# Image rows in four rooms instead of two, and attention loops that mix two heads in one step

## The edit

The token stage gets four rooms for image rows (`ROOMS`), one for each image of two pairs; all waits on `xin` count by room. In `attend` the exponentials get four rooms (`PROBS`), `mix` takes two heads at a time and alternates between them within each half of the keys, the scores of batch n+2 go two per step through the whole of batch n, and the first attended batch starts after the scores of batch 1. For the second attention, the loads for `shifted`, for the values and for the final division are issued by GpSimd instead of SP. ScalarE loads the high parts of queries and keys one group earlier.

```diff
-        xin = sb("xin", [P, 2, 32, C])
+        xin = sb("xin", [P, ROOMS, 32, C])
...
-            with sp.Fori(0, B // 2) as i:
-                for u in range(2):
-
-                    sp.wait_ge(parts_done, 2 * i + u + 1)
-                    sp.dma_start(xin[:, u, :, :].rearrange("p j c -> p (j c)"),
-                                 x_v[bass.ds(2 * i + u, 1)].rearrange("a p f -> (a p) f")).then_inc(x_loaded[u], 16)
-                    sp.wait_ge(txt_done, 2 * i + u + 1)
+            with sp.Fori(0, B // ROOMS) as i:
+                for room in range(ROOMS):
+                    n, u = ROOMS * i + room, room % 2
+
+                    sp.wait_ge(parts_done, n + 1)
+                    sp.dma_start(xin[:, room, :, :].rearrange("p j c -> p (j c)"),
+                                 x_v[bass.ds(n, 1)].rearrange("a p f -> (a p) f")).then_inc(x_loaded[room], 16)
+                    sp.wait_ge(txt_done, n + 1)
...
-                    dve.wait_ge(x_loaded[u], 32 * i + 16 * pair + 16)
-
-                    dve.wait_ge(parts_done, n + 1)
-                    v = xin[:, u, :, :].rearrange("p (q r) c -> p q r c", r=8)
+                    dve.wait_ge(x_loaded[2 * pair + u], 16 * i + 16)
+
+                    dve.wait_ge(parts_done, n + 1 + ROOMS - SLOTS)
+                    v = xin[:, 2 * pair + u, :, :].rearrange("p (q r) c -> p q r c", r=8)
...
-        prob = sb("prob", [HALF, 2, 2, T])
+        prob = sb("prob", [HALF, PROBS, 2, T])
...
+        def load_t(eng, n):
+
+            if local:
+                return
+            u = n % 2
+            landed = t_first if n == 0 else t_loaded[u]
+            need(eng, shifted_ready, HEADS * (n - 1))
+            eng.wait_ge(t_built[u], 1)
+            g = groups[:, T * n:T * n + T].rearrange("(h k c) t -> k c h t", h=HEADS, k=2)
+            for half in range(2):
+                eng.dma_start(qt[u][LOW_AT:ROWS, half, :, :], low(0, n)).then_inc(landed, 16)
+                eng.dma_start(qt[u][HALF:MAX_AT, half, :, :], g[0, 0:7]).then_inc(landed, 16)
+            eng.dma_start(kt[u][LOW_AT:ROWS, :, :], low(1, n)).then_inc(landed, 16)
+            eng.dma_start(kt[u][HALF:MAX_AT, :, :], g[1, 0:7]).then_inc(landed, 16)
...
+                if n + 3 < B:
+                    load_s(n + 3)
+                if local:
+                    if n + 2 < B:
+                        load_v(sp, n + 2)
                 if n + 1 < B:
                     store_max(n + 1)
                 if n >= 1:
                     store_out(n - 1)
+                if local and n >= 2:
+                    load_final(sp, n - 2)
...
                 build(pool, 1)
+                for n in range(B):
+                    if n + 1 < B:
+                        load_t(pool, n + 1)
+                    if n + 2 < B:
+                        load_v(pool, n + 2)
+                    if n >= 2:
+                        load_final(pool, n - 2)
+                load_final(pool, B - 2)
+                load_final(pool, B - 1)
...
-            def mix(n, h):
-                if h == 0:
+            def mix(n, pair):
+
+                if pair == 0:
                     pe.wait_ge(v_copied, n + 1)
-                if h % 2 == 0:
-                    need(pe, o_copied, 4 * n + h // 2 + 1 - 2)
-                pe.wait_ge(exp_done, HEADS * n + h + 1)
-                to = pO[2 * HD * (h % 2):2 * HD * (h % 2) + 2 * HD, h // 2 % 2, 0:T]
+                need(pe, o_copied, 4 * n + pair + 1 - 2)
+                pe.wait_ge(exp_done, HEADS * n + 2 * pair + 2)
                 for half in range(2):
-                    last = pe.matmul(to, vrow[:, n % 2, half, h, :], prob[:, h % 2, half, :], start=(half == 0),
-                                     stop=(half == 1))
-                last.then_inc(weighted, 1)
+                    for h in (2 * pair, 2 * pair + 1):
+                        to = pO[2 * HD * (h % 2):2 * HD * (h % 2) + 2 * HD, pair % 2, 0:T]
+                        last = pe.matmul(to, vrow[:, n % 2, half, h, :], prob[:, h % PROBS, half, :], start=(half == 0),
+                                         stop=(half == 1), skip_group_check=True)
+                        if half == 1:
+                            last.then_inc(weighted, 1)
...
+            for h in range(6):
+                scores(1, h)
+            shifted(0, 0)
+            shifted(0, 1)
+            scores(1, 6)
+            scores(1, 7)
             for n in range(B):
                 more = n + 1 < B
-                shifted(n, 0)
-                for h in range(HEADS):
-                    if h + 1 < HEADS:
-                        shifted(n, h + 1)
-                    if more and h == 0:
+                after = n + 2 < B
+                for pair in range(HEADS // 2):
+                    if pair < 3:
+                        shifted(n, 2 * pair + 2)
+                        shifted(n, 2 * pair + 3)
+                    elif more:
+                        shifted(n + 1, 0)
+                        shifted(n + 1, 1)
+                    if more and pair == 0:
                         values(n + 1)
-                    first = 0 if n == 0 else 4
-                    if more and 2 * h + first < HEADS:
-                        scores(n + 1, first + 2 * h)
-                        scores(n + 1, first + 2 * h + 1)
-                    if more and 2 * h + first == HEADS:
+                    if more and pair == 2 and not local:
+                        own_spread(n + 1)
+                    mix(n, pair)
+                    if more and pair == 0:
                         maxima(n + 1)
-                    if more and h == 6 and not local:
-                        own_spread(n + 1)
-                    if n + 2 < B and h >= 6:
-                        scores(n + 2, 2 * h - 12)
-                        scores(n + 2, 2 * h - 11)
-                    mix(n, h)
+                    if after:
+                        scores(n + 2, 2 * pair)
+                        scores(n + 2, 2 * pair + 1)
...
-                need(act, weighted, HEADS * n + h + 1 - 2)
-                act.activation(prob[:, h % 2, :, :], pT[:, h % 2, 0:2 * T].rearrange("p (a t) -> p a t", a=2), ACT.Exp,
+                need(act, weighted, HEADS * n + h + 1 - PROBS)
...
+            for which in range(2):
+                load_a(act, which, 2 * GROUP, GROUP, range(8))
...
-                    if more and h == 1:
+                    if more and h == 3:
                         values(n + 1)
-                    if more and h == (4 if n == 0 else 2):
                         maxima(n + 1)
                     if n + 2 < B and h == 4 and local:
                         move(n + 2)
-                    if more and h == 6 and not local:
+                    if more and h == 7 and not local:
                         own_term(n + 1)
-                    ahead = n // GROUP + 2
+                    ahead = n // GROUP + 3
...
+                maxima(1, h)
+            if local:
+                by_head(2)
             for n in range(B):
-                more = n + 1 < B
-                if more:
-                    for h in range(0 if n == 0 else 4, HEADS):
-                        maxima(n + 1, h)
-                out(n, 0)
-                if local and n + 2 < B:
-                    by_head(n + 2)
-                out(n, 1)
-                if n >= 2:
-                    divide(n - 2)
-                out(n, 2)
-                if n + 2 < B:
-                    for h in range(4):
-                        maxima(n + 2, h)
-                out(n, 3)
+                for pair in range(HEADS // 2):
+                    out(n, pair)
+                    if n + 2 < B:
+                        maxima(n + 2, 2 * pair)
+                        maxima(n + 2, 2 * pair + 1)
+                    if pair == 1 and n >= 2:
+                        divide(n - 2)
+                    if pair == 3 and local and n + 3 < B:
+                        by_head(n + 3)
```

More of the change, by code:

```diff
@@ L486, in tokens @@
     PAIRS = B // 2
+    ROOMS = 2 * SLOTS
     with ExitStack() as ctx:
         sb, ps, sem = allocators(nc, ctx, "tok")
-        xin = sb("xin", [P, 2, 32, C])
+        xin = sb("xin", [P, ROOMS, 32, C])
         inner = sb("inner", [P, 2, 4, C])
@@ L498, in tokens @@
         pacc = ps("pacc", [P, 2, 512])
-        x_loaded = [sem(f"x_loaded{u}") for u in range(2)]
+        x_loaded = [sem(f"x_loaded{u}") for u in range(ROOMS)]
         txt_loaded = [sem(f"txt_loaded{u}") for u in range(2)]
@@ L516, in _ @@
         def _(sp):
-            with sp.Fori(0, B // 2) as i:
-                for u in range(2):
-                    sp.wait_ge(parts_done, 2 * i + u + 1)
-                    sp.dma_start(xin[:, u, :, :].rearrange("p j c -> p (j c)"),
-                                 x_v[bass.ds(2 * i + u, 1)].rearrange("a p f -> (a p) f")).then_inc(x_loaded[u], 16)
-                    sp.wait_ge(txt_done, 2 * i + u + 1)
+            with sp.Fori(0, B // ROOMS) as i:
[5 more added lines that the diff above has]
```

(104 more changed lines are left out.)

## What the kernel has to compute

```python
# x: (16, 64, 64, 128), txt: 128 tokens per image; tokens T = 64 + 128 = 192, 8 heads of 16
y = conv3x3_depthwise(x, conv_w) + conv_b
y = reduce_window(y, add, (1, 8, 8, 1), stride 8) / 64
h = concatenate([y.reshape(b, 64, C), txt], axis=1)

def L0_attn(x):                       # score loop 1
    qkv = x @ W_qkv + b_qkv
    w = einsum('btc,bsc->bts', q * scale, k * scale)
    w = softmax(w)
    return einsum('bts,bsc->btc', w, v)

def L1_lsh_attn(qk, v):               # score loop 2: only tokens of the same or the previous chunk
    dots = einsum('bcie,bcje->bcij', bq, bk) * D ** -0.5
    dots = where(self_mask, -50000.0, dots)
    return einsum('bcij,bcje->bcie', softmax(dots), bvv)
```

## The kernel as it stood

| what | before |
|---|---|
| measured time, median of 3 | 3379.04 us |
| the profiled execution's own time | 3379.61 us |
| its span in the profile | 3377.8 us |
| TensorE matmul busy | 1827.2 us (54%) |
| VectorE busy | 2037.0 us (60%) |
| ScalarE busy | 825.0 us (24%) |
| GpSimd busy | 594.2 us (18%) |
| mean granted TensorE clock | 0.748 |

### Its profile

How to read it: one execution, slowest core, us unless ns; L and a number is a source line. 1 busy time by engine, 2 the same in 40 slices (tenths; PEclk the granted TensorE clock), 3 DMA queues, 4 the chain that set the end, 5 groups by cost and what they waited for, 6 DMA issues and landing times. The chain is left out here.

```text
span 3377.8 us, 36616 instructions
## 1 busy us (share of the span) xinstructions
PE 1827.2 (54%) x9065; PEld 1213.6 (36%) x9065; DVE 2037.0 (60%) x5727; ACT 825.0 (24%) x1965; POOL 594.2 (18%) x671
## 2 busy tenths in 40 slices
PE   4757982954339988142762322222323775388760
PEld 4724551632226643041431212212222432266550
DVE  5745752335865652322339999999998136355652
ACT  1143431523003322110431120111212431133220
POOL 0002212031330000325000000000000004752516
PEclk6678996967559998575886666666666887699985
DMA  6535432101046613033118000000000110254432
GB/s 233 209 86 90 103 88 77 37 28 61 19 53 128 131 41 124 12 99 42 54 35 292 0 0 0 0 0 0 0 1 0 38 55 30 80 149 126 131 95 57
DMA packets 287679, 236.92 MB, mean 70 GB/s; under 512 B 71483, under 2 KB 264152, under 8 KB 285198
## 3 DMA queue, kind: packets, MB, share of 16 engines
q1 hardware_dynamic: 234254, 184.06, 18.7%
q10 hardware_dynamic: 39424, 24.41, 3.8%
q0 software_dynamic: 13824, 26.43, 3.1%
HBM read 145.14 MB, written 83.23 MB: 68 GB/s over the span
## 5 line engine op out<-in xcount | busy, mean ns | idle before, releaser
L1109 PE MATMUL a_pO<-a_prob,a_vrow 96*32 96x192 f32 x1024 | 214.6, 333 | 3.6 <-ACT a_prob L1177 3.5
L2076 PE MATMUL f3b_up<-f_w_up,f3b_xt 128*128 x540 | 180.7, 417 | 34.8 <-DVE f3b_xt L2129 27.7
L1218 DVE TENSOR_REDUCE a_peak<-a_pS 96x2 f32<-96x384 f32 x256 | 131.0, 550 | 113.6 <-PE a_pS L1068 60.1
L1177 ACT ACTIVATE a_prob<-a_pT 96x384 f32<-96x384 f32 x256 | 122.5, 486 | 186.0 <-PE a_pT L1098 176.2
L3668 POOL TENSOR_TENSOR hT<-f_y,hT 128x128 f32 (+1 forms) x24 | 10.9, 455 | 815.9 <-ACT f_y L3793 815.9
L2135 DVE TENSOR_TENSOR f3b_hidden<-f3b_up,f3b_first 128x128 f32<-128x128 f32 x270 | 78.7, 291 | 119.1 <-ACT f3b_first L2114 118.2
L2114 ACT ACTIVATE f3b_first<-f3b_up 128x128 f32<-128x128 f32 x270 | 75.0, 278 | 302.7 <-PE f3b_up L2076 298.9
L3820 DVE MATCH_REPLACE8 f_sel_proc<-f_top,f_sel_proc 128x256 f32<-128x256 f32 x360 | 144.8, 410 | 0.0
L3689 PE MATMUL f_turn<-cst,f_sel_proc 128*128 128x128 f32 x48 | 13.4, 434 | 229.6 <-DVE f_sel_proc L3847 229.6
L3813 DVE MAX8 f_top<-f_sel_proc 128x8 f32<-128x256 f32 x360 | 134.1, 415 | 0.0
L3689 PE MATMUL f_turn<-cst,f_sel_in 128*128 128x128 f32 x96 | 23.6, 427 | 197.4 <-DVE f_sel_in L3832 197.4
(11 more groups left out here) (605 smaller groups left out, 5231.5 us busy)
## 6 DMA issues: line engine op xcount, KB each, us to landing
tok_xin<-in_x_dram SPq DMA_DIRECT2D x16, 2048.0 KB
f_xs<-zeros SPq DMA_DIRECT2D x43, 512.0 KB, 4.7
f3b_x<-f_xs SPq DMA_DIRECT2D x270, 64.0 KB
f_ys<-f3b_y SPq DMA_DIRECT2D x270, 64.0 KB
a_qA<-parts ACTq DMA_DIRECT2D x112, 96.0 KB, 3.3
a_kA<-parts ACTq DMA_DIRECT2D x112, 96.0 KB, 3.1
a_final<-scratch SPq DMA_DIRECT2D x80, 96.0 KB, 2.1
scratch<-a_o SPq DMA_DIRECT2D x128, 48.0 KB, 2.7
```

What stands on the lines that cost most here:

```text
L1109: last = pe.matmul(to, vrow[:, n % 2, half, h, :], prob[:, h % 2, half, :], start=(half == 0), stop=(half == 1))
L1177: act.activation(prob[:, h % 2, :, :], pT[:, h % 2, 0:2 * T].rearrange("p (a t) -> p a t", a=2), ACT.Exp, scale=scale).then_inc(exp_done, 1)
L1218: dve.tensor_reduce(peak[:, n % 2, :, h], pS[:, h % 2, 0:2 * T].rearrange("p (a t) -> p a t", a=2), AX, ALU.max).then_inc(max_done, 1)
L2076: pe.matmul(up[:, b % 2, 0:2 * F], xt[:, b % 2, :], w_up[:, :, :, :].rearrange("p e k f -> p (e k f)")[:, bass.ds(e * (2 * F), 2 * F)], st ...
```

## Measured

The edit saved 1.1% of the run time.

The changed kernel takes 3342.68 us (median of 4 runs, 3339.99 to 3348.15) against 3381.58 us beside it: a ratio of 0.989, interval 0.9871 to 0.9909. That is faster by 38.9 us, less than half of the 81 us forecast (3379.04 to 3298), and 0.7 us outside the range of 3260 to 3342 us, which is less than the spread of the four runs. The profiled execution has a span of 3340.8 us, 37.0 us less than before.

The account below looks back on a forecast made before the run. The prediction took VectorE to bound the token stage and TensorE both score loops. Its terms, 27 + 25 + 32 = 84 us less a few us for batch 1's scores, gave 3298 us, range 3260 to 3342.

Parts of the forecast that it names:

- Token stage: Token stage, 36 to 156 us: four rooms let loads start two images earlier, returning about 27 of VectorE's 34.2 us wait.
- The turn between bf16 and fp32: Both score loops: one mix for two heads pays nearly 0.2 us once less per pair, 128 pairs, about 25 us.
- The overlap of two heads: Both score loops: alternating heads on different output partitions overlap in part, likelier than not, 0.25 us per pair, 32 us.
- the sum: Whole kernel: 27 + 25 + 32 = 84 us saved, less a few us, giving 3298 us.
- In both score loops TensorE sets the pace: Both score loops: TensorE is busy about 38.4 us of 40, against 28.0 and 24.2 on VectorE.
- VectorE's 28 of 40 us leaves room for that: Score loops: VectorE, busy 28 of 40 us, can absorb the heads' overlap gain, but not much more.
- The slow side: Second loop: GpSimd issues nine or ten loads per batch too slowly, 6 us more per batch, end near 3420 us.
- a few us for batch 1's scores: Score loops: batch 1's scores now stand ahead of the first shifted scores, costing a few us.
- The forecast of about 3325 us without the overlap: Whole kernel: if the two heads' passes don't overlap, the time is about 3325 us instead of 3298.

## Afterwards

### Why the prediction was partly right and wrong in its size

**Token stage: right, a little less.** The prediction was that VectorE would get back 27 of the 34.2 us it waited for image rows. With four rooms the wait is 9.3 us and the stage ends 24.8 us earlier. With this part alone the kernel took 3358.03 us beside 3378.05, 20.0 us less: 5.3 us are given back before the first score loop ends.

**The turn between bf16 and fp32: right.** It was priced at nearly 0.2 us, saved once per pair of heads. When both heads of a pair were made to write the same output partitions, the mix took 1.59 us from the last bf16 matmul before it to the next one after (1110.57 to 1112.16 us), against 2 x 0.94 us for two heads before; less one bf16 step of 0.09, the turn saved is 0.2 us.

**The overlap of two heads: right in kind, too small for a pair.** I gave it 0.25 us per pair, 32 us in all. A pair's mix takes 0.84 us, and 1.49 us with both heads on the same partitions, so the overlap is 0.65 us; the order of the heads within the pair doesn't matter (3341.28 us with one head after the other, 3342.68 us as changed). Turn and overlap together take 0.85 us off a pair. Of this, much was lost in waits: with the heads on the same partitions the kernel took 3371.54 us, so the overlap brought 28.9 us (24.8 if each kernel is taken against the kernel before beside it). That this is near the 32 us of the sum is luck: the overlap was priced at less than half of its 0.65 us per pair, and of the 83 us that 128 such pairs make, about a third arrived. The Trainium skill, page "TensorE: Matmul & The Clock Gate", section "Measured speedup vs the span model", gives 2.38 times for three column tiles. The trace agrees in kind, 1.49 / 0.84 = 1.8 times for two.

**The step that failed: "In both score loops TensorE sets the pace", with "VectorE's 28 of 40 us leaves room for that".** This judged VectorE by its share of busy time, and not by when in a batch it works. The sum gave both loops the same gain. The second gave 34.9 us (first to last output 188.7 to 153.8 us), and the first lost 21.0 us (from the token stage's end to its own, 310.6 to 331.6 us). The main cause of the small total is a block on VectorE in the first loop: the division stands in the middle of a batch, ahead of the maxima of the next scores, and its loads were moved behind four stores. It stood in the middle before as well, but the old program took no scores between heads 2 and 5 of a batch, so nobody waited for it. The new order takes scores in every step. TensorE runs out of score buffers: its matmuls waited 30.1 us for the maxima in this loop, where they had waited 0.7 us before. In one batch looked at closely it idles 1.81 us, and its granted clock is then 0.50 for some 6 us of the 13.75. Before, the clock was 1.00 from 300 to 460 us; now it was 0.69 to 0.76.

Two edits of order show it. With the division's loads issued ahead of the stores the kernel took 3319.11 us, 23.6 less. With the whole division also moved to the first step of a batch, where VectorE idled, it took 3283.65 us: the wait for the maxima was 0.5 us in the loop, the clock was 1.00 again and the stretch with the first loop 269.4 us, 41.2 us less than before. A batch went from 12.90 us before, and 14.2 us in the changed kernel, to 9.7 us; the 3.2 us below the kernel before are near four times the 0.85 us per pair. The whole kernel then beats the forecast of 3298 us by 14 us. So the mechanism foreseen was worth more than forecast, and its gain in the first loop was lost in a wait that the same change made.

**The second loop's 34.9 us came by another mix than the sum had.** With both heads on the same partitions, so with the turn saved and no overlap, this stretch already took 164.3 us, 24.4 less than before; the overlap added 10.5 us. The turn is worth 0.2 us for each of 64 pairs, 13 us of the 24.4. Part of the rest is a wait that the prediction put at nothing. Before, TensorE waited once a batch for VectorE's last work on the maxima (1060 to 1160 us):

```profile
L1080 PE MATMUL a_pM<-bf_ident,a_peak_parts 96*24 96x96 bf16 x14 | 1.8, 210 | 3.9 <-DVE a_peak_parts L1231 3.9
```

The new order takes the scores earlier, and this wait is 0.8 us in the changed kernel. Over both loops the new order without the overlap was no gain at all, since the first loop's loss outweighs the second's gain. With the token stage alone the kernel took 20.0 us less than the kernel before, and with the new order on the same partitions 14.1 us less (3371.54 beside 3385.66; VectorE's copies are 0.2 us longer in it). The sum had 25 us of gain there.

Why the loads issued first gave only part: in that kernel the division ran beside GpSimd's copies, and VectorE's last addition took 1.50 us instead of 0.36, so that TensorE still waited 1.53 us. The Trainium skill, page "SBUF — State Buffer", section "SBUF: two separate sides", holds that VectorE and GpSimd share a pair of ports as an exclusive lock, which a VectorE operation with two SBUF inputs meets against a GpSimd operation that reads SBUF. The trace agrees: the addition has two such inputs, started 0.3 us after a copy did (340.16 and 339.88 us), and ended 0.2 us after it. No run took the copy away alone.

**The slow side did not happen.** It was that GpSimd could not issue the second loop's loads fast enough. Its issues take 0.53 to 0.60 us each, ten per batch, 5.6 us of a batch of 11.6 us (eleven batches, 1049.17 to 1176.98 us by the starts of the division). The second loop has waits of its own (TensorE 1.75 us idle before 1087.37 us, clock 0.91 to 0.96). They stand before the shifted scores, which read what GpSimd's loads bring, so a late load is not ruled out; what ends them was not tried.

**Small losses.** The sum took off a few us for batch 1's scores standing ahead of the first shifted ones. The first exponential came 5.4 us later after the token stage than before (102.4 us for 97.0) and, in the second loop, 8.5 us later after the first loop's end (525.0 for 516.5). Between the first loop's end and the second's first output 5.5 us were added. Spreading the sixteen loads that ScalarE issues ahead of its first exponential over the first batch changed nothing (3343.73 us), so they don't explain it, and it stays open. The forecast of about 3325 us without the overlap does not follow from its own sum, which gives 3298 + 32 = 3330.

### What to carry to other kernels

When a change shortens the work of the engine that sets the pace, draw the other engines' work along one period of the new loop, not as a share of it: one block of 2.5 us (385.26 to 387.76 us) between a result and its consumer cost the first loop more than its whole gain on TensorE. Put work that nobody waits for (a division, a final sum) where its engine idles, and issue its loads a period ahead, not behind stores. A short wait of TensorE can have a second price in its clock, so look at the granted clock of each stretch. Removing about 2.5 us of waiting per batch shortened a batch by 4.5 us (14.2 to 9.7); the other 2 us, an estimate from these figures, are what the clock cost.

### What the runs showed that I had not expected

- Matmuls of 32 output columns on different output partitions overlap in fp32 in either order of issue: eight records in 0.84 and 0.85 us, and 1.49 us on the same partitions.
- In the first loop TensorE's clock fell from 1.00 to 0.50 after an idle time of only 1.5 to 1.8 us, with full work right before and after it, and stayed there some 6 us; with such waits gone it was 1.00 from 280 to 400 us. But not every such wait did this. In the changed kernel's second loop TensorE idled 1.75 us before 1087.37 us and the clock stayed at 1.00; it fell only after the next wait, 2.38 us before 1099.75 us. What makes the difference stays open.

```profile
1086.00:1088.00 2.00, 0.63 (x8) 0.67 (x8) 1.97 (x6) 0.09 (x1) 2.00 (x4) 1.00 0.93 145
1088.00:1090.00 2.00, 2.00 (x24) 1.47 (x23) 0.96 (x4) 0.82 (x2) 0.09 (x1) 1.00 0.80 131
...
1100.00:1102.00 2.00, 2.00 (x15) 1.34 (x13) 1.97 (x6) 0.97 (x2) 0.00 (x0) 0.50 0.61 114
```

- A VectorE addition of 128 x 192 fp32 took 1.50 us beside a GpSimd copy of 16 x 1536 bf16, and 0.36 us otherwise.
- The changed kernel's first loop does fewer TensorE instructions per 40 us than the loop before, although each pair of heads costs 0.85 us less when nothing is waited for and the clock is full.
